# Gate and up products with the tokens as weights, and the down product one four later, in a mixture-of-experts stage

## The chip, the cores and the metric

The kernel runs on one NeuronCore of a Trainium2 chip. The time is that of one execution on the device, in microseconds. Three runs of the kernel before took 3360.93, 3366.95 and 3368.62 us; the median is 3366.95 us.

## What is computed

A block of a transformer on x (2 x 1024 tokens of width 256, float32): a gated delta-rule attention, a layer norm and a residual, then a mixture of 64 experts with 6 of them for each token, a shared expert, a layer norm and a residual. The change touches the routed experts alone:

```python
h = jax.nn.silu(jnp.einsum('ech,ehf->ecf', buf, w_gate)) * jnp.einsum('ech,ehf->ecf', buf, w_up)
out = jnp.einsum('ecf,efh->ech', h, w_down)
...
return jax.ops.segment_sum(gathered * w, tok, num_segments=Tn)
```

`buf` holds up to 48 tokens for each of the 64 experts; H is 256, F is 96.

## The kernel before

The program runs in five blocks one after the other: setup, the delta rule (by far the longest), routing, the experts, and the final sum. Only `experts` (from line 1455) is touched.

The 64 experts are worked off in 16 fours. A four is two pairs: experts q*2, q*2+1 of the lower half (0 to 31) and of the upper half (32 to 63). One pair of a lower and an upper expert shares a tile of 112 rows: 48 tokens of the one in rows 0 to 47, 48 of the other in rows 64 to 111 (`half_rows`). Per four q:

- SP loads the weights: four of `w_gate_up` (line 1488) and two of `w_down` (line 1489), into one of two buffers (q % 2).
- POOL copies the tokens' numbers (line 1510), issues two indirect gathers of their rows into one of four buffers `gathered` (line 1515), and later two indirect adds of the weighted results into tables in DRAM (line 1530).
- TensorE turns the gathered rows (`turn`, line 1566: four transposes), forms the gate and up products (line 1577: 16 matmuls, weights loaded, 48 tokens moving), and the down product (line 1584: four matmuls).
- ACT copies the turned rows to SBUF (line 1601) and takes Silu of the gate product (line 1603).
- DVE multiplies by the up product (line 1614: `hidden`) and scales the down product by the routing weights (line 1618: four instructions, `scaled`).

The order is written out by hand on each engine. TensorE runs up(q), turn(q+1), down(q). POOL issues the gathers of fours 0 to 3 and add(0); then, in a loop, add(q) and the gathers of four q+3:

```python
gather(3, 3)
add(0, 0)
with pool.Fori(1, FOURS // 4) as r:
    for w in range(4):
        add(4 * r + w - 3, (w + 1) % 4)
        gather(4 * r + w, w)
```

add(q) waits until the adds of four q-1 have landed and until the scaling of q is done (`weighted`). SP loads the weights of four q+2 when the down product of q is done (`downed`). In the profile every float32 matmul stands as two records, a transpose as one.

Of the kernel before, what the change touches and what calls it, by code (L numbers as in the profile page):

```python
# [5 lines left out]
ALU = mybir.AluOpType  # L6
ACT = mybir.ActivationFunctionType
# [5 lines left out]
P = 128  # L13
# [1440 lines left out]

def experts(nc, io, k):


    with ExitStack() as ctx:
        def sb(name, shape, dt=F32):
            return ctx.enter_context(nc.sbuf_tensor(name, shape, dt))  # L1460

        ps = [ctx.enter_context(nc.psum_tensor(f"moe_bank{i}", [P, 512], F32)) for i in range(8)]
        w_in = sb("w_gate_up", [P, 2, NTAB, 2, KT, F])
        w_down = sb("w_down", [F, 2, NTAB, H])
        PAIRS = NTAB // 2
# [3 lines left out]
        act_g = sb("act_g", [F, NTAB * CAP])  # L1469
        hidden = sb("hidden", [F, 2, NTAB * CAP])  # L1470
        scaled = sb("scaled", [SLOTS, 4, PAIRS, H])

        half_rows = lambda a: slice(a * HALF, a * HALF + CAP)
        credit = sb("credit", [1, 1])
        s = sems(ctx, nc, "pool_started located " +
                 "turned turn_out upped silued multiplied downed weighted w_in_0 w_in_1 gathered_0 gathered_1 gathered_2 gathered_3 " +
                 " ".join(f"added_{t}" for t in range(NTAB // 2)) + " scaled_cleared")
        FOURS = E // NTAB

        block = ctx.enter_context(nc.Block())  # L1480

        @block.sync
        def _(sp):
            def load(q, h):

                for a in range(2):
                    for j in range(PAIRS):
                        sp.dma_start(w_in[:, h, 2 * a + j], io["w_gate_up"][bass.ds(q * PAIRS + a * (E // 2) + j, 1)].rearrange("o p g k f -> (o p) g k f")).then_inc(s[f"w_in_{h}"], 16)
                    sp.dma_start(w_down[:, h, 2 * a:2 * a + 2], io["w_down"][bass.ds(q * PAIRS + a * (E // 2), PAIRS)].rearrange("e f h -> f e h")).then_inc(s[f"w_in_{h}"], 16)

            for h in range(2):
                load(h, h)
            with sp.Fori(0, FOURS // 2 - 1) as r:
                for h in range(2):
                    sp.wait_ge(s["downed"], 2 * r + h + 1)
                    load(2 * r + 2 + h, h)
            for h in range(2):
                sp.wait_ge(s[f"w_in_{h}"], 16 * (NTAB + 2) * (FOURS // 2))

        @block.gpsimd  # L1500
        def _(pool):
            g = nc.gpsimd

            def gather(q, w):

                if not (isinstance(q, int) and q < 4):
                    used = in_register(pool, q - 3)
                    pool.wait_ge(s["pool_started"], 1)
                    pool.wait_ge(s["weighted"], used)
                g.tensor_copy(at[:, w], k.slots[:, bass.ds(q * PAIRS, PAIRS)]).then_inc(s["located"], 1)  # L1510
                made = in_register(pool, q + 1)
                pool.wait_ge(s["pool_started"], 1)
                pool.wait_ge(s["located"], made)
# [4 lines left out]
            def add(q, w):  # L1518

                done = in_register(pool, q + 1)  # L1520
                if not (isinstance(q, int) and q == 0):
                    landed = in_register(pool, 16 * q)
                    pool.wait_ge(s["pool_started"], 1)
                    for t in range(PAIRS):
                        pool.wait_ge(s[f"added_{t}"], landed)
                else:
                    pool.wait_ge(s["pool_started"], 1)
                pool.wait_ge(s["weighted"], done)
# [4 lines left out]
            g.memset(credit[:], 0.0).then_inc(s["pool_started"], 1)  # L1533
            for q in range(3):
                gather(q, q)

            gather(3, 3)
            add(0, 0)
            with pool.Fori(1, FOURS // 4) as r:
                for w in range(4):  # L1540
                    add(4 * r + w - 3, (w + 1) % 4)
                    gather(4 * r + w, w)
            for q in range(FOURS - 3, FOURS):
                add(q, q % 4)
            for t in range(PAIRS):
                pool.wait_ge(s[f"added_{t}"], 16 * FOURS)

        def per_four(eng, body):
            with eng.Fori(0, FOURS // 2) as r:
                for h in range(2):  # L1550
                    body(2 * r + h, r, h)

        @block.tensor
        def _(pe):
            te = nc.tensor

            def turn(r, w):

                h = w % 2
                landed = in_register(pe, 16 * PAIRS * (r + 1))  # L1560
                pe.wait_ge(s["pool_started"], 1)
                pe.wait_ge(s[f"gathered_{w}"], landed)
# [6 lines left out]
            def body(q, r, w, last=False):  # L1569
                h, r2 = w % 2, 2 * r + w // 2  # L1570
                pe.wait_ge(s[f"w_in_{h}"], 16 * (NTAB + 2) * (r2 + 1))
                pe.wait_ge(s["turn_out"], q + 1)
                for g in range(2):
                    for t in range(NTAB):
                        i = (g * NTAB + t) * CAP
                        for kt in range(KT):
                            mm = te.matmul(ps[2 + h][0:F, i:i + CAP], w_in[:, h, t, g, kt], xgT[:, h, t % 2, kt, half_rows(t // 2)],
                                           start=(kt == 0), stop=(kt == KT - 1))
                mm.then_inc(s["upped"], 1)
                if not last:  # L1580
                    turn(r + w // 3, (w + 1) % 4)
                pe.wait_ge(s["multiplied"], q + 1)
                for t in range(NTAB):
                    mm = te.matmul(ps[4 + h][half_rows(t // 2), (t % 2) * H:(t % 2 + 1) * H], hidden[:, h, t * CAP:(t + 1) * CAP],
                                   w_down[:, h, t], start=True, stop=True)
                mm.then_inc(s["downed"], 1)

            turn(0, 0)
            with pe.Fori(0, FOURS // 4 - 1) as r:
                for w in range(4):  # L1590
                    body(4 * r + w, r, w)
            for w in range(4):
                body(FOURS - 4 + w, FOURS // 4 - 1, w, w == 3)

        @block.scalar
        def _(act):
            a = nc.scalar

            def body(q, r, h):
                act.wait_ge(s["turned"], q + 1)  # L1600
                a.copy(xgT[:, h].rearrange("p t k s -> p (t k s)"), ps[h][:, 0:PAIRS * KT * SLOTS]).then_inc(s["turn_out"], 1)
                act.wait_ge(s["upped"], q + 1)
                a.activation(act_g[:], ps[2 + h][0:F, 0:NTAB * CAP], ACT.Silu).then_inc(s["silued"], 1)

            per_four(act, body)

        @block.vector
        def _(dve):
            v = nc.vector

            def body(q, w):
                h = w % 2
                dve.wait_ge(s["silued"], q + 1)
                v.tensor_tensor(hidden[:, h], ps[2 + h][0:F, NTAB * CAP:2 * NTAB * CAP], act_g[:], ALU.mult).then_inc(s["multiplied"], 1)
                dve.wait_ge(s["downed"], q + 1)
                for t in range(NTAB):
                    a, j = t // 2, t % 2
                    mm = v.tensor_scalar(scaled[half_rows(a), w, j], ps[4 + h][half_rows(a), j * H:(j + 1) * H],
                                         xg[half_rows(a), w, j, bass.ds(H + a * (E // 2) + j + q * PAIRS, 1)], None, ALU.mult)
# [4 lines left out]
            with dve.Fori(0, FOURS // 4) as r:  # L1624
                for w in range(4):
                    body(4 * r + w, w)


def combine(nc, io, k, out):
# [114 lines left out]
```

## Time and profile before

| | us |
|---|---|
| median of three runs | 3366.95 |
| profiled execution | 3359.45 |
| its span in the profile | 3357.7 |
| busy in the span: TensorE / DVE / ACT / POOL | 3066.2 / 2361.8 / 1953.0 / 1797.2 |

The span is what the profiler saw between the first and the last instruction of the profiled execution; its own time is 1.75 us longer. Times in the profile are microseconds from the span's start. The experts' stage lies between about 3137 and 3297 us. Most of the busy time above belongs to the delta rule; the share of an engine in the whole span says nothing of the stage of the change, so views are taken by stretch. A busy TensorE is not TensorE at its peak, since matmuls are pipelined and overlap. The granted clock is the share of 2.4 GHz that TensorE was given.

### The profile page before, as it was taken

The page shows a single profiled execution, that of the slowest core. Times are in us where ns is not written, and L with a number is a line of the kernel's source. Part 1 is how long each engine was busy: PE and PEld are TensorE (multiplying, and loading weights), DVE is VectorE, ACT ScalarE, POOL GpSimd, SP SyncE. Part 2 cuts the span into 40 slices and gives each one's busy share as a digit, 9 for nine tenths or more (in the row PEclk, how much of TensorE's full clock was granted, in tenths as well). Part 3 has the DMA queues.
Part 4 walks back from the last instruction along what each step waited for, and adds up shares of the span by engine and source line. Part 5 has one row for each costly group of instructions (what it writes and reads, how often), then busy time and mean ns, then how long its engine had stood idle before and what let it go on. Part 6 is the DMA issues. An engine that isn't in the chain of part 4 may idle for free. (4 is left out here: it accounts for less than half of the span.)

```text
span 3357.7 us, 150552 instructions
## 1 busy us (share of the span) xinstructions
PE 3066.2 (91%) x57280; PEld 2420.7 (72%) x57280; DVE 2361.8 (70%) x5828; ACT 1953.0 (58%) x5384; POOL 1797.2 (54%) x3922
## 2 busy tenths in 40 slices
PE   3499999999999999999999999999999999965791
PEld 2477777777777777777777777777777777743470
DVE  2377777777777777777777777777777777776424
ACT  2266666666666666666666666666666666652001
POOL 1255556555555556555565555655556555550363
PEclk9699999999999999999999999999999999987655
DMA  9201110011000010001010101000101010111486
GB/s 120 55 15 29 22 28 21 25 22 25 25 25 20 24 26 19 29 16 31 19 31 16 30 19 28 22 25 20 25 25 25 21 25 25 19 27 32 117 200 133
DMA packets 113591, 122.49 MB, mean 36 GB/s; under 512 B 16436, under 2 KB 105492, under 8 KB 113044
## 3 DMA queue, kind: packets, MB, share of 16 engines
q1 hardware_dynamic: 107928, 113.84, 15.3%
q0 software_dynamic: 5632, 8.26, 1.4%
q8 instruction: 16, 0.26, 0.0%
q14 instruction: 15, 0.12, 0.0%
HBM read 103.65 MB, written 17.60 MB: 36 GB/s over the span
## 5 line engine op out<-in xcount | busy, mean ns | idle before, releaser
L868 DVE SCALAR_TENSOR_TENSOR conv<-raw,conv_w,conv 128x256 f32<-128x256 f32 x1560 | 773.7, 503 | 448.2 <-ACT conv L746 411.1
L1101 POOL TENSOR_TENSOR core_ms<-core_ss,q_scale 128x2 f32<-128x2 f32 x256 | 72.7, 284 | 1032.9 <-ACT squares L799 1032.9
L503 PE MATMUL bank<-xT,w_proj 128*128 (+1 forms) x2080 | 563.7, 394 | 45.0 <-DMA w_proj<-in_w_proj 45.0
L786 ACT COPY rounds<-pair_bank 128x768 f32<-128x768 f32 x516 | 409.1, 793 | 247.1 <-PE pair_bank L582 247.1
L920 DVE TENSOR_TENSOR plus_one<-rounds,ident_half 128x256 f32<-128x256 f32 x774 | 410.8, 531 | 198.9 <-ACT rounds L786 188.7
L582 PE MATMUL pair_bank<-rounds 64*64 64x64 f32 x18576 | 457.1, 225 | 3.0 <-ACT rounds L786 3.0
L582 PEld LDWEIGHTS pair_bank<-rounds 64*64 64x64 f32 x18576 | 370.8, 134 | 111.1 <-issue 111.1
L503 PEld LDWEIGHTS bank<-xT,w_proj 128*128 128x128 f32 x2080 | 356.2, 191 | 104.1 <-issue 67.4
L773 ACT ACTIVATE vb<-bank,v_scale 128x128 f32<-128x128 f32 x516 | 161.6, 369 | 439.9 <-PE bank L534 439.9
L582 PE MATMUL pair_bank<-rounds,plus_one 64*64 64x64 f32 x10320 | 282.5, 221 | 22.8 <-DVE plus_one L920 5.3
L653 PE MATMUL bank<-w_out,gated 128*128 128x256 f32 x1024 | 285.8, 401 | 9.1
L503 PE MATMUL bank<-xT,w_z 128*128 (+1 forms) x1032 | 291.3, 405 | 0.0
L1095 POOL TENSOR_TENSOR state_d<-state,s_dec 128x512 f32<-128x512 f32 x256 | 265.5, 1037 | 13.7 <-POOL q_scale L1078 13.6
L582 PEld LDWEIGHTS pair_bank<-rounds,plus_one 64*64 64x64 f32 x10320 | 225.1, 135 | 49.8 <-issue 49.8
L1049 POOL TENSOR_TENSOR rn<-ssq,pow_half 128x8 f32<-128x8 f32 x130 | 235.4, 1810 | 34.6 <-DVE ssq L897 34.6
L805 ACT ACTIVATE core_n<-bank,core_f 128x128 f32<-128x128 f32 x512 | 160.6, 367 | 143.6 <-POOL core_f L1109 143.6
L1087 POOL TENSOR_TENSOR qg<-kkq,e_blk 128x128 f32<-128x128 f32 x516 | 242.8, 501 | 0.0
L746 ACT ACTIVATE conv<-raw,conv_w 128x256 f32<-128x256 f32 x520 | 236.1, 501 | 8.4
L1107 POOL TENSOR_TENSOR core_rs<-core_var,pow_half 128x2 f32<-128x2 f32 x256 | 197.4, 771 | 21.3
L653 PEld LDWEIGHTS bank<-w_out,gated 128*128 128x128 f32 x1024 | 173.4, 189 | 44.9 <-issue 22.9
L503 PEld LDWEIGHTS bank<-xT,w_z 128*128 128x128 f32 x1032 | 174.9, 189 | 37.4 <-issue 22.0
L742 ACT COPY raw<-bank 128x512 f32<-128x512 f32 x260 | 155.2, 597 | 64.4 <-PE bank L503 64.4
(277 smaller groups left out, 6488.3 us busy)
## 6 DMA issues: line engine op xcount, KB each, us to landing
e_blk<-e_rows SPq DMA_DIRECT2D x260, 128.0 KB, 4.0
g_blk<-g_rows SPq DMA_DIRECT2D x262, 64.0 KB, 3.4
w_gate_up<-in_w_gate_up SPq DMA_DIRECT2D x64, 192.0 KB, 3.5
w_proj<-in_w_proj SPq DMA_DIRECT2D x17, 512.0 KB, 4.0
table<-zeros_wide SPq DMA_DIRECT2D x32, 264.0 KB, 9.6
part<-table SPq DMA_DIRECT2D x32, 256.0 KB, 10.5
w_down<-in_w_down SPq DMA_DIRECT2D x32, 192.0 KB, 4.3
w_z<-in_w_proj SPq DMA_DIRECT2D x17, 256.0 KB, 3.0
```

What stands on the lines that cost most here:

```text
L503: mm = te.matmul(bank[bk][:, place * 2 * BLK:(place + 1) * 2 * BLK], w, k.xT[:, kt, bass.ds(rr * 2, 2)].rearrange("p c b i -> p b c i"), s ...
L582: return te.matmul(rounds_out[u_half(o), b, p, out], left(b, p, u_half(h)), right(b, p, u_half(h)), start=True, stop=True)
L653: mm = te.matmul(bank[2][:, 0:H], gated[:, u].rearrange("p b i -> p (b i)"), w_out[:, u], start=(u == 0), stop=(u == 1))
L746: a.activation(conv[:, t], raw[:, t, :, 0:BLK], ACT.Copy, scale=conv_w[:, t, 0:1]).then_inc(s["tap_in"], 1)
L773: mm = a.activation(vb[:, 2 * q + p, b], bank[2][:, (2 + b) * P:(3 + b) * P], ACT.Copy, scale=v_scale[:, p, b:b + 1])
L786: a.copy(rounds[:, i % 2].rearrange("p b s w x -> p b (s w x)"), pair_bank[:, :, 0:6 * C]).then_inc(s["ul_out"], 1)
L868: v.scalar_tensor_tensor(out=conv[:, t], in0=raw[:, t, :, w:w + BLK], scalar=conv_w[:, t, w:w + 1], in1=conv[:, t], op0=ALU.mult, op1=ALU. ...
L920: v.tensor_tensor(plus_one[:].rearrange("p b s x -> p (b s) x"), rounds[:, i % 2, :, :, L_].rearrange("p b s x -> p (b s) x"), k.ident_hal ...
L1049: g.tensor_tensor(rn[:].rearrange("p k s b -> p (k s b)"), ssq[:].rearrange("p k s b -> p (k s b)"), k.pow_half[:], ALU.pow).then_inc(s["r ...
L1087: mm = g.tensor_tensor(qg[:, 2 * q + p, b], twice(kkq[:, q, b, p, 2]), e_blk[:, :, b, p * C:(p + 1) * C], ALU.mult)
L1095: g.tensor_tensor(f(state_d), f(state), s_dec[:, slot].rearrange("p b u -> p (b u)").unsqueeze(2).broadcast_to([P, 2 * B, D]), ALU.mult).t ...
L1107: g.tensor_tensor(core_rs[:], core_var[:], k.pow_half[:, 0:B], ALU.pow).then_inc(s["f_steps"], 1)
```

## The change

It is confined to `experts`, which is written out without loops.

- Gate and up: the turned tokens are now the loaded operand (columns 0 to 63 for the lower expert, 48 for the upper one: `wide_rows`), and the weights of gate and up move, 192 columns at once. The result has tokens in rows and gate and up side by side. Eight matmuls per four instead of 16.
- `hidden` thus has tokens in rows (112 x 192). It is turned by two transposes (`turn_hidden`) into a new pair of banks, and ACT copies the result to `hiddenT`, the loaded operand of the down product.
- TensorE's order is up(q), down(q-1), turn(q+1), turn_hidden(q).
- The loads of `w_gate_up` wait for `upped`, those of `w_down` for `downed`, each with semaphores of its own.
- POOL's order stays: add(q), then the gathers of four q+3.

Cut to its core:

```diff
         @block.sync
-                    sp.wait_ge(s["downed"], 2 * r + h + 1)
-                    load(2 * r + 2 + h, h)
+            for q in range(FOURS):
+                h = q % 2
+                if q >= 2:
+                    sp.wait_ge(s["upped"], q - 1)
+                ...
+                        sp.dma_start(w_in[:, h, 2 * a + j], io["w_gate_up"][e]).then_inc(s[f"w_in_{h}"], 16)
+                if q >= 2:
+                    sp.wait_ge(s["downed"], q - 1)
+                ...
         @block.gpsimd
+            for q in range(4):
+                gather(q)
+            for q in range(FOURS):
+                add(q)
+                if 1 <= q < FOURS - 3:
+                    gather(q + 3)
         @block.tensor
-                for g in range(2):
-                    for t in range(NTAB):
-                        i = (g * NTAB + t) * CAP
-                        for kt in range(KT):
-                            mm = te.matmul(ps[2 + h][0:F, i:i + CAP], w_in[:, h, t, g, kt], xgT[:, h, t % 2, kt, half_rows(t // 2)],
+                for j in range(PAIRS):
+                    for kt in range(KT):
+                        for a in range(2):
+                            mm = te.matmul(ps[2 + h][wide_rows[a], j * 2 * F:(j + 1) * 2 * F], xgT[:, h, j, kt, wide_rows[a]],
+                                           w_in[:, h, 2 * a + j, :, kt], start=(kt == 0), stop=(kt == KT - 1))
                 mm.then_inc(s["upped"], 1)
+            def turn_hidden(q):
+                h = q % 2
+                pe.wait_ge(s["multiplied"], q + 1)
+                for j in range(PAIRS):
+                    mm = te.transpose(ps[6 + h][0:F, j * SLOTS:(j + 1) * SLOTS], hidden[:, h, j], k.ident[0:SLOTS, 0:SLOTS])
+                mm.then_inc(s["hidden_turned"], 1)
+            turn(0)
+            for q in range(FOURS):
+                up(q)
+                if q >= 1:
+                    down(q - 1)
+                if q + 1 < FOURS:
+                    turn(q + 1)
+                turn_hidden(q)
+            down(FOURS - 1)
         @block.scalar
+            take_turned(0)
+            for q in range(FOURS):
+                ...
+                a.activation(act_g[:], ps[2 + h][0:SLOTS, 0:PAIRS * 2 * F].rearrange("p (j g f) -> p j g f", j=PAIRS, g=2)[:, :, 0], ACT.Silu).then_inc(s["silued"], 1)
+                if q + 1 < FOURS:
+                    take_turned(q + 1)
+                act.wait_ge(s["hidden_turned"], q + 1)
+                a.copy(hiddenT[:, h].rearrange("p j s -> p (j s)"), ps[6 + h][0:F, 0:PAIRS * SLOTS]).then_inc(s["hidden_out"], 1)
         @block.vector
+            for q in range(FOURS):
+                ...
+                v.tensor_tensor(hidden[:, h], ...
+                if q >= 1:
+                    scale(q - 1)
+            scale(FOURS - 1)
```

TensorE's order in the steady part, before, with the waits that begin each piece (moe_bank is PSUM; `gathered` stands for turn, `w_gate_up` for up, `w_down` for down):

```order
L1577 MATMUL moe_bank<-gatheredT,w_gate_up 96x48 [waits turn_out,w_in_0]
L1577 MATMUL moe_bank<-gatheredT,w_gate_up 96x48 x15
L1566 MATMUL moe_bank<-ident,gathered 128x112 [waits gathered_1,pool_started]
L1566 MATMUL moe_bank<-ident,gathered 128x112 x3
L1584 MATMUL moe_bank<-w_down,hidden 48x256 [waits multiplied]
L1584 MATMUL moe_bank<-w_down,hidden 48x256 x3
L1577 MATMUL moe_bank<-gatheredT,w_gate_up 96x48 [waits turn_out,w_in_1]
```

And after the change, from the last two matmuls of up(1) on, with line numbers of the changed kernel:

```order
L1553 MATMUL moe_bank<-w_gate_up,gatheredT 64x192
L1553 MATMUL moe_bank<-w_gate_up,gatheredT 48x192
L1572 MATMUL moe_bank<-w_down,hiddenT 48x256 [waits hidden_out,w_down_0]
L1572 MATMUL moe_bank<-w_down,hiddenT 48x256 x3
L1543 MATMUL moe_bank<-ident,gathered 128x112 [waits gathered_2]
L1543 MATMUL moe_bank<-ident,gathered 128x112 x3
L1561 MATMUL moe_bank<-ident,hidden 96x112 [waits multiplied]
L1561 MATMUL moe_bank<-ident,hidden 96x112
L1553 MATMUL moe_bank<-w_gate_up,gatheredT 64x192 [waits turn_out,w_in_0]
```

The down product, which stood behind the turn of the next four, now stands behind the next four's up product, and so behind that four's turn and ACT's copy too.

SP's queue in the steady part, before; one burst of six loads behind one wait:

```order
L1488 ISA [waits downed]
L1488 DMA w_gate_up<-in_w_gate_up 128x384
L1488 ISA
L1488 DMA w_gate_up<-in_w_gate_up 128x384
L1489 ISA
L1489 DMA w_down<-in_w_down 96x2x256
```

And after the change:

```order
L1490 DMA w_gate_up<-in_w_gate_up 128x384 [waits upped]
L1490 DMA w_gate_up<-in_w_gate_up 128x384 x3
L1495 DMA w_down<-in_w_down 96x2x256 [waits downed]
L1495 DMA w_down<-in_w_down 96x2x256
L1490 DMA w_gate_up<-in_w_gate_up 128x384 [waits upped]
```

Two waits per four stand there instead of one, and the loads of one kind wait behind those of the other.

## Rows read from the trace of the kernel before

**Rows 1.** The page: the span, and TensorE's granted clock in 40 slices.
```profile
span 3357.7 us, 150552 instructions
...
PEclk9699999999999999999999999999999999987655
```

**Rows 2.** Busy time by stretch: stretch and length, each engine, clock, DMA share, GB/s.
```profile
core 0: us, PE busy (x) PEld busy (x) DVE busy (x) ACT busy (x) POOL busy (x), PEclk, DMA share, GB/s
3147.00:3293.00 146.00, 129.35 (x704) 103.96 (x704) 33.87 (x80) 13.73 (x32) 78.47 (x72) 0.50 0.71 171
...
3058.00:3061.30 3.30, 3.30 (x7) 1.90 (x7) 3.20 (x4) 1.12 (x3) 0.00 (x0) 0.50 0.00 0
3061.40:3064.70 3.30, 2.81 (x7) 0.82 (x5) 1.26 (x2) 0.46 (x1) 0.00 (x0) 1.00 0.00 0
```

**Rows 3.** Timeline, the first four: start, length, engine, line, operation, idle before it.
```profile
3147.11 0.98 PE L1566 MATMUL moe_bank<-ident,gathered 112*128 112x112 f32 x4 [17.25 <-DMA gathered<-token_rows,slot_rows]
...
3148.13 0.53 ACT L1601 COPY gatheredT<-moe_bank 128x448 f32<-128x448 f32 x1 [58.74 <-PE moe_bank L1566]
...
3148.71 5.36 PE L1577 MATMUL moe_bank<-gatheredT,w_gate_up 128*96 128x48 f32 x32 [0.62 <-ACT gatheredT L1601]
```

**Rows 4.** Timeline, all engines, from the gathers behind A(3) to A(5).
```profile
3189.16 1.07 POOL L1515 DMA_INDIRECT gathered<-token_rows,slot_rows  x1 [0.89 <-POOL slot_rows L1510]
...
3190.19 0.86 SPq L1488 DMA_DIRECT2D w_gate_up<-in_w_gate_up  x2
3190.54 1.03 POOL L1515 DMA_INDIRECT gathered<-token_rows,slot_rows  x1 [0.30 <-DMA table<-scaled,slot_rows]
...
3196.05 0.98 PE L1566 MATMUL moe_bank<-ident,gathered 112*128 112x112 f32 x4 [0.79 <-DMA gathered<-token_rows,slot_rows]
...
3196.96 1.96 PE L1584 MATMUL moe_bank<-w_down,hidden 96*48 96x256 f32 x8
...
3197.42 0.22 PEld L1584 LDWEIGHTS moe_bank<-w_down,hidden 96*48 96x48 f32 x2 [0.21 <-issue]
3197.85 0.22 PEld L1584 LDWEIGHTS moe_bank<-w_down,hidden 96*48 96x48 f32 x2 [0.21 <-issue]
...
3199.11 1.78 DVE L1618 TENSOR_SCALAR scaled<-moe_bank,gathered 48x256 f32<-48x256 f32 x4 [3.10 <-PE moe_bank L1584]
...
3201.81 1.51 POOL L1530 DMA_INDIRECT table<-scaled,slot_rows  x1 [2.17 <-DVE scaled L1618]
```

**Rows 5.** Timeline of POOL: adds of fours 0, 3, 13 and 15.
```profile
3159.73 1.57 POOL L1530 DMA_INDIRECT table<-scaled,slot_rows  x1 [8.29 <-DVE scaled L1618]
3161.60 1.48 POOL L1530 DMA_INDIRECT table<-scaled,slot_rows  x1 [0.30 <-issue]
...
3184.79 1.50 POOL L1530 DMA_INDIRECT table<-scaled,slot_rows  x1 [2.19 <-DVE scaled L1618]
...
3270.27 1.51 POOL L1530 DMA_INDIRECT table<-scaled,slot_rows  x1 [2.34 <-DVE scaled L1618]
...
3286.33 1.45 POOL L1530 DMA_INDIRECT table<-scaled,slot_rows  x1 [4.83 <-DVE scaled L1618]
```

**Rows 6.** Tile `gathered`, POOL, 3190.3 to 3191: issue to landing of the gather at 3190.54.
```profile
DMA to landing us min/median/max: 5.4/5.4/5.4
```

**Rows 7.** The same view, 3149 to 3151: four 3's two gathers, no loads issued since 3143.
```profile
L1515 POOL DMA_INDIRECT gathered<-token_rows,slot_rows x2: 997/1012/1027, 3149.1 to 3150.4; - x2
...
DMA to landing us min/median/max: 3.0/3.5/4.0
```

**Rows 8.** The same view, 3142 to 3144: four 1's two gathers.
```profile
L1515 POOL DMA_INDIRECT gathered<-token_rows,slot_rows x2: 997/1012/1027, 3142.3 to 3143.7; - x2
...
DMA to landing us min/median/max: 7.5/7.7/8.0
```

**Rows 9.** Tile `table`, POOL, 3159 to 3162: the two adds of four 0.
```profile
DMA to landing us min/median/max: 3.5/4.0/4.5
```

More of the change, by code:

```diff
@@ L1460, in sb @@
             return ctx.enter_context(nc.sbuf_tensor(name, shape, dt))
[L1462 to L1465, printed above, removed]
+        PAIRS, FOURS = NTAB // 2, E // NTAB
         at = sb("slot_rows", [SLOTS, 4, PAIRS, 2], U32)
@@ L1468, in experts @@
         xgT = sb("gatheredT", [P, 2, PAIRS, KT, SLOTS])
-        act_g = sb("act_g", [F, NTAB * CAP])
-        hidden = sb("hidden", [F, 2, NTAB * CAP])
+        w_in = sb("w_gate_up", [P, 2, NTAB, 2, KT, F])
+        w_down = sb("w_down", [F, 2, NTAB, H])
+        act_g = sb("act_g", [SLOTS, PAIRS, F])
+        hidden = sb("hidden", [SLOTS, 2, PAIRS, F])
+        hiddenT = sb("hiddenT", [F, 2, PAIRS, SLOTS])
         scaled = sb("scaled", [SLOTS, 4, PAIRS, H])
         half_rows = lambda a: slice(a * HALF, a * HALF + CAP)
[L1474 to L1478, printed above, removed]
+        wide_rows = (slice(0, HALF), slice(HALF, SLOTS))
+        ps = [ctx.enter_context(nc.psum_tensor(f"moe_bank{i}", [P, 512], F32)) for i in range(8)]
+        s = sems(ctx, nc, "located turned turn_out upped silued multiplied hidden_turned hidden_out downed weighted scaled_cleared "
+                          + " ".join(f"{n}_{h}" for n in ("w_in", "w_down") for h in range(2)) + " "
+                          + " ".join(f"gathered_{w}" for w in range(4)) + " " + " ".join(f"added_{t}" for t in range(PAIRS)))
         block = ctx.enter_context(nc.Block())
@@ L1483, in _ @@
         def _(sp):
[L1484 removed]
+            for q in range(FOURS):
+                h = q % 2
+                if q >= 2:
+                    sp.wait_ge(s["upped"], q - 1)
                 for a in range(2):
                     for j in range(PAIRS):
[L1488 to L1498 removed]
+                        e = a * (E // 2) + q * PAIRS + j
+                        sp.dma_start(w_in[:, h, 2 * a + j], io["w_gate_up"][e]).then_inc(s[f"w_in_{h}"], 16)
+                if q >= 2:
+                    sp.wait_ge(s["downed"], q - 1)
+                for a in range(2):
+                    e = a * (E // 2) + q * PAIRS
+                    sp.dma_start(w_down[:, h, 2 * a:2 * a + 2], io["w_down"][e:e + PAIRS].rearrange("e f h -> f e h")).then_inc(s[f"w_down_{h}"], 16)
+            for h in range(2):
+                sp.wait_ge(s[f"w_in_{h}"], 16 * NTAB * (FOURS // 2))
+                sp.wait_ge(s[f"w_down_{h}"], 16 * 2 * (FOURS // 2))
         @block.gpsimd
@@ L1502, in _, with gather @@
             g = nc.gpsimd
[L1504 to L1513, printed above, removed]
+            def gather(q):
+                w = q % 4
+                if q >= 4:
+                    pool.wait_ge(s["weighted"], q - 3)
+                g.tensor_copy(at[:, w], k.slots[:, q * PAIRS:(q + 1) * PAIRS]).then_inc(s["located"], 1)
+                pool.wait_ge(s["located"], q + 1)
                 for t in range(PAIRS):
@@ L1516, in gather, with add @@
                                          bounds_check=TOKENS - 1, oob_is_err=True).then_inc(s[f"gathered_{w}"], 16)
[L1518 to L1523, printed above, removed]
+            def add(q):
+                w = q % 4
+                if q >= 1:
                     for t in range(PAIRS):
[L1525 to L1528, printed above, removed]
+                        pool.wait_ge(s[f"added_{t}"], 16 * q)
+                pool.wait_ge(s["weighted"], q + 1)
                 for t in range(PAIRS):
@@ L1555, in _, with turn @@
             te = nc.tensor
[L1557 to L1562, printed above, removed]
+            def turn(q):
+                h, w = q % 2, q % 4
+                pe.wait_ge(s[f"gathered_{w}"], 16 * PAIRS * (q // 4 + 1))
                 for j in range(PAIRS):
@@ L1579, in body @@
                 mm.then_inc(s["upped"], 1)
-                if not last:
-                    turn(r + w // 3, (w + 1) % 4)
+            def turn_hidden(q):
+                h = q % 2
                 pe.wait_ge(s["multiplied"], q + 1)
-                for t in range(NTAB):
-                    mm = te.matmul(ps[4 + h][half_rows(t // 2), (t % 2) * H:(t % 2 + 1) * H], hidden[:, h, t * CAP:(t + 1) * CAP],
-                                   w_down[:, h, t], start=True, stop=True)
-                mm.then_inc(s["downed"], 1)
@@ L1588, in _, with down @@
[L1588 to L1593, printed above, removed]
+                for j in range(PAIRS):
+                    mm = te.transpose(ps[6 + h][0:F, j * SLOTS:(j + 1) * SLOTS], hidden[:, h, j], k.ident[0:SLOTS, 0:SLOTS])
+                mm.then_inc(s["hidden_turned"], 1)
+            def down(q):
+                h = q % 2
+                pe.wait_ge(s[f"w_down_{h}"], 16 * 2 * (q // 2 + 1))
+                pe.wait_ge(s["hidden_out"], q + 1)
+                if q >= 2:
+                    pe.wait_ge(s["weighted"], q - 1)
+                for j in range(PAIRS):
+                    for a in range(2):
+                        mm = te.matmul(ps[4 + h][half_rows(a), j * H:(j + 1) * H], hiddenT[:, h, j, half_rows(a)],
+                                       w_down[:, h, 2 * a + j], start=True, stop=True)
+                mm.then_inc(s["downed"], 1)
@@ L1609, in _, with scale @@
             v = nc.vector
[L1611 to L1614, printed above, removed]
+            def scale(q):
+                h, w = q % 2, q % 4
                 dve.wait_ge(s["downed"], q + 1)
[L1616 to L1619, printed above, removed]
+                for a in range(2):
+                    for j in range(PAIRS):
+                        e = H + a * (E // 2) + q * PAIRS + j
+                        mm = v.tensor_scalar(scaled[half_rows(a), w, j], ps[4 + h][half_rows(a), j * H:(j + 1) * H],
+                                             xg[half_rows(a), w, j, e:e + 1], None, ALU.mult)
                 mm.then_inc(s["weighted"], 1)
@@ L1623, in _ @@
             dve.wait_ge(s["scaled_cleared"], 1)
-            with dve.Fori(0, FOURS // 4) as r:
-                for w in range(4):
-                    body(4 * r + w, w)
+            for q in range(FOURS):
+                h = q % 2
+                dve.wait_ge(s["silued"], q + 1)
+                if q >= 2:
+                    dve.wait_ge(s["hidden_turned"], q - 1)
+                v.tensor_tensor(hidden[:, h], ps[2 + h][0:SLOTS, 0:PAIRS * 2 * F].rearrange("p (j g f) -> p j g f", j=PAIRS, g=2)[:, :, 1],
+                                act_g[:], ALU.mult).then_inc(s["multiplied"], 1)
+                if q >= 1:
+                    scale(q - 1)
+            scale(FOURS - 1)
 def combine(nc, io, k, out):
```

29 lines of the change are left out of this document (6 added, 23 removed).

## The prediction

> **What bounds the kernel now.** The page gives a span of 3357.7 us and a full TensorE clock until the last tenth [rows 1]. The change lies in that tail, in the experts' stage, so I read the stage first as a whole and then as one turn of its loop. By the busy time by stretch, the stage (3147 to 3293 us) has TensorE busy for 129.35 of 146 us at a granted clock of 0.50, that is 1.2 of 2.4 GHz, with the DMA engines 0.71 busy [rows 2]. TensorE at 89% looks like the bound, and the change halves its largest piece. The timeline says otherwise.
>
> The stage does 16 fours of experts. I follow them by the first indirect add of each, A(q). A(0) is at 3159.73 and A(15) at 3286.33 [rows 5]: 126.6 us for 15 steps, 8.44 each. The order ties them in a ring. POOL issues the gather of four q+3 only behind add(q), and TensorE turns four q+1 ahead of the down product of four q. So A(q) needs the rows of q+1, whose gather was issued behind A(q-2). One turn of the ring is two fours, and A(3) to A(5), 3184.79 to 3201.81, took 17.02 us [rows 4, 5]. Its pieces:
> - the two adds and two gathers on POOL, to the issue of the second gather at 3190.54: 5.75
> - from that issue to its landing: 5.4 [rows 6]
> - to the first transpose at 3196.05: 0.11 (TensorE had idled 0.79 us for this DMA)
> - turn, to the start of the down product at 3196.96: 0.91
> - down, to the start of the scaling on DVE at 3199.11: 2.15
> - scaling 1.78, and to the add 0.92.
>
> These add up to 17.02. TensorE's up product (5.36 us for 32 matmul records, two for each float32 matmul [rows 3]) is not in the ring at all: it runs while the gather is under way.
>
> **The change, part by part.** *Up product.* Before, each of the 32 records loads 96 columns of weights and streams 48: 5.36/32, about 0.17 us each. After, there are 16 records that load 64 or 48 columns and stream 192, and they write two different halves of PSUM's partitions. The down product already has that form: its weights come every 0.43 us in twos (3197.42, 3197.85), and eight records of 256 columns take 1.96 us [rows 4], where eight in single file would take 8 x 0.43 = 3.4. So two halves run side by side. For 192 columns a pair costs 0.43 x 192/256 = 0.32, eight pairs 2.56, with the start 2.6 us. TensorE gains 2.7 us per four, 44 us over the stage.
>
> *Transposes of the hidden rows.* Two per four, 0.98/4, about 0.25 us each with the latency [rows 3]. They follow turn(q+1) and are hidden by ACT's copy of the turned tokens (0.53 [rows 3]). Without that cover each ring turn would pay some 0.4. ACT's copy of the turned hidden rows is half as wide (about 0.4) and ends under the 2.6 us of up.
>
> *The later down product.* The order becomes up(q), down(q-1), turn(q+1), turn_hidden(q), so down(q) now comes behind up(q+1), and that behind turn(q+1). The ring still has two fours, because the gathers keep their place behind the adds, but the up product and ACT's copy are now inside it. From turn to up takes 1.60 us (3147.11 to 3148.71 [rows 3]), then 2.6 of up: 4.20 stand where 0.91 stood, **plus 3.29 us per turn of the ring**.
>
> *Straight-line code.* Register instructions between the scalings and ahead of the adds go. Between 0 and 0.3 us per turn; I take 0.2 off. What fetching of longer code costs no row shows; the straight first gathers run as fast as those in the loop (1.0 each), so I put it at nothing.
>
> *Weights.* The same bytes. The w_gate_up loads wait for `upped`, but in SP's queue they stand behind the w_down loads that wait for `downed`, so each burst of six still starts with the scaling (3190.19 before [rows 4]), and a buffer is refilled more than one four ahead of its use. Nothing waits for it, but the burst shares the DMA engines with the gather.
>
> *The landing, d.* With nothing else under way a gather lands in 3.0 us [rows 7], the low bound; behind the two bursts of the start it took 7.5 to 8.0 [rows 8], the high bound; with a burst started between the two gathers, 5.4 [rows 6]. After the change two fours run at TensorE's pace (down 1.7, to up 1.6, up 2.6: 5.9 us) and then wait for rows. The second one's scaling, and with it its burst, starts 5.9 behind the first one's, 3.2 behind A(q); before it was 5.4 (3190.19 against 3184.79). The 5.4 us of landing are nearest; since a part of the burst will be past, I take 5.0.
>
> *The clock.* One ring turn has some 12 us (2 x 5.9) of nearly gapless TensorE work and then a wait of several us. In the stretch 3058 to 3061.3 TensorE was busy throughout at 0.50, and in the next its clock was 1.00 [rows 2]; so it may rise in the second half of such a stretch and fall in the wait. The first four of the pair, which is the one in the ring, then runs mostly at the low level. Bounds: nothing, or its TensorE pieces halved, 2.5 us (0.35 of turn, 1.3 of up, 0.85 of down). I take 0.5.
>
> **Sum.** Ring: 17.02 - 5.4 + 3.29 - 0.2 - 0.5 + 5.0 = 19.2 us per two fours. Start: up(0) at 3148.71, then up 2.6, turn(1) to up(1) 1.6, up(1) 2.6, 2.15, 1.78, 0.92, and 0.4 for gather(1), which lands at 3151.6 (8.0 behind its issue [rows 8]): A(0) = 3160.7. A(1) waits until add(0) has landed: 1.87 to its second half, 3.5 to 4.5 of landing [rows 9], 0.92; about 6.5, A(1) = 3167.2. Then six turns, 115.2: A(13) = 3282.4. The last two adds have no gather between them and wait for the landing, 6.5 each (8 before): A(15) = 3295.4, against 3286.33: **plus 9.1 us**. What follows the last add is untouched. The profiled execution took 3359.45 us, which gives 3368.5; the median of the three runs is 3366.95, 7.5 higher, and on it I predict **3376 us**. Without help of the clock it is +15 with d at 5.4, +30 at 8.0 and 0 at 3.0.
>
> **Rivals.**
> - *TensorE's saving comes through (faster).* For: TensorE is the busiest engine of the stage, and its work per four falls from about 8 us (5.36 + 0.98 + 1.96 less the overlapping ends) to 5.9. Against: its work was outside the ring. It decides only if the ring gets below POOL's own floor, two adds and two gathers with their waits (5.75 + 1.03 + 0.92 = 7.7 per four, 15.4 per turn). That needs the full clock in the whole ring (-2.5 instead of -0.5) and a landing near 3.2: 17.02 - 5.4 + 3.29 - 0.2 - 2.5 + 3.2 = 15.4. Then A(15) = 3167.2 + 92.4 + 13 = 3272.6, 14 us less: 3353. Chance 0.11.
> - *No difference.* Either the clock stays high with d = 5.0 (ring 17.2, A(15) = 3283.4, -3), or the bursts pass before the gathers and d = 3.5 (ring 17.7, 3286.4, 0). For: DMA work per us falls when the period grows. Against: rows 6 and 8. 3364 to 3367, to 3373 with a mixture. Chance 0.33.
> - *The halves of up don't run side by side* (same bank, different halves; but down does just that). Up takes 5.1, the ring 21.7, 15 us more: 3391. Chance 0.06.
>
> The Trainium skill (TensorE: Matmul & The Clock Gate, "Why this matters for your kernels") says that sustained matmul work lifts the throttle and that idle gaps between bursts bring it back. Rows 2 agree with the first half; no row of this stage shows the second. By the lift alone the sum would be that of the second rival, by both that of the forecast.
>
> **How the numbers follow.** The forecast, a ring of 18.9 to 20.5 us and +7 to +17, has 0.50. A measurement here can tell about 0.2%, 7 us, from no change. Slower: 0.50 + 0.06 = 0.56; the same 0.33; faster 0.11. The range, 3360 to 3392, holds the forecast, the no-difference cases and the side-by-side failure; it leaves out the faster rival and the end of d = 8.0.
>
> **What would show it.** Right: adds in pairs, some 7.7 and 11.5 us apart, with about 19 us from A(q) to A(q+2); TensorE idle before each second turn until a gather lands, for 5 us or more and not 0.8; TensorE busy far below 89% in the stage; up at 2.6 us at 1.2 GHz; hidden transposes and ACT's second copy with nobody waiting. Wrong: adds evenly 7.7 apart with POOL never waiting for `scaled` (the first rival); a clock of 1.00 through most of the stage (the second); up records in single file (the third); a wait for w_gate_up or w_down ahead of a matmul, which I put at nothing.

## The result and the profile after

| | before | after |
|---|---|---|
| median of the runs compared, us | 3365.69 (10 runs) | 3376.11 (10 runs) |
| ratio after to before | | 1.0033, 95% interval 1.0023 to 1.0044 |
| profiled execution, us | 3359.45 | 3371.78 |
| its span, us | 3357.7 | 3370.0 |
| A(0), A(15) | 3159.73, 3286.33 | 3161.74, 3297.88 |
| A(0) to A(15) | 126.60 | 136.14 |

The change makes the kernel 0.33% slower; 3376 us was forecast. The medians differ by 10.4 us, the two profiled executions by 12.3. Of the 12.3 us between the two spans, 9.5 lie between A(0) and A(15). The rest is small: the first gather is issued 1.4 us later (3138.67 before, 3140.09 now), from there to A(0) it takes 0.6 more, and what follows A(15) 0.75 more.

The page's span and granted clock [rows 1]:

```profile
span 3370.0 us, 149717 instructions
...
PEclk8699999999999999999999999999999999978765
```

The stage as a whole, by the busy time by stretch, in the columns of [rows 2]; below it three stretches of one turn of the ring:

```profile
3147.00:3300.00 153.00, 75.68 (x480) 48.69 (x480) 33.93 (x80) 17.86 (x48) 78.55 (x73) 0.67 0.67 165
...
3188.70:3199.60 10.90, 1.99 (x22) 1.27 (x18) 2.12 (x5) 0.33 (x1) 7.31 (x7) 0.69 0.85 224
3199.70:3206.40 6.70, 6.36 (x33) 4.02 (x34) 0.79 (x3) 1.10 (x3) 3.13 (x4) 0.50 0.39 73
3206.50:3213.20 6.70, 2.79 (x29) 1.84 (x27) 3.35 (x8) 1.10 (x3) 3.41 (x4) 1.00 0.87 240
```

TensorE was busy for 129.35 of 146 us [rows 2] and is now busy for 75.68 of 153. Its busy time in the stage went down by 41%, and the stage became longer. The waits of TensorE in the same stretch say where the work went. First after (engine and what it wanted, the releaser: us in all, times, longest):

```profile
PE moe_bank L1543 <- DMA gathered<-token_rows,slot_rows: 74.6, 11, 17.3
PE moe_bank L1553 <- ACT gatheredT L1592: 6.0, 14, 0.7
PE moe_bank L1553 <- DMA w_gate_up<-in_w_gate_up: 2.5, 1, 2.5
```

And the first line of the same view before:

```profile
PE moe_bank L1566 <- DMA gathered<-token_rows,slot_rows: 22.6, 7, 17.2
```

The longest of each is the start, which both have. Without it the wait for gathered rows grew from 5.4 to 57.3 us. Nearly all of the 54 us that TensorE no longer works it now spends waiting for rows that were not asked for any sooner.

One turn of the ring, A(3) to A(5), which answers to [rows 4, 5], in the timeline of all engines:

```profile
3188.66 1.50 POOL L1521 DMA_INDIRECT table<-scaled,slot_rows  x1 [3.58 <-DVE scaled L1614]
...
3194.35 1.03 POOL L1511 DMA_INDIRECT gathered<-token_rows,slot_rows  x1 [0.30 <-issue]
...
3199.70 1.01 PE L1543 MATMUL moe_bank<-ident,gathered 112*128 112x112 f32 x4 [9.01 <-DMA gathered<-token_rows,slot_rows]
...
3201.42 2.80 PE L1553 MATMUL moe_bank<-w_gate_up,gatheredT 128*64 128x192 f32 x16 [0.34 <-ACT gatheredT L1592]
...
3204.00 1.92 PE L1572 MATMUL moe_bank<-w_down,hiddenT 96*48 96x256 f32 x8
...
3205.97 1.78 DVE L1614 TENSOR_SCALAR scaled<-moe_bank,gathered 48x256 f32<-48x256 f32 x4 [0.99 <-PE moe_bank L1572]
...
3207.44 1.51 PE L1553 MATMUL moe_bank<-w_gate_up,gatheredT 128*64 128x192 f32 x16 [0.52 <-ACT gatheredT L1592]
...
3208.65 1.51 POOL L1521 DMA_INDIRECT table<-scaled,slot_rows  x1 [4.69 <-DVE scaled L1614]
```

The landing of the two gathers behind A(3), A(4), A(5) and A(7), by the view of the tile `gathered` around 3194, 3203, 3214 and 3232; the turns followed here run through the odd ones:

```profile
DMA to landing us min/median/max: 5.3/5.4/5.6
...
DMA to landing us min/median/max: 2.9/3.0/3.1
...
DMA to landing us min/median/max: 4.4/4.8/5.2
...
DMA to landing us min/median/max: 3.6/4.7/5.7
```

The turn takes 19.99 us and adds up like the turn of the kernel before: 5.69 on POOL to the issue of the second gather, 5.3 until it lands, 0.05 to the first transpose, 1.72 from turn to up, 2.58 from up to down, 1.97 from down to the scaling, 2.68 to the add. Before, the same list had 0.91 in the place of 1.72 + 2.58. TensorE had idled 9.01 us when the rows came. The bracket of the last row shows the other side: POOL waits 4.69 us for the scaling, where it waited 2.17 [rows 4].

Not every turn is that long. POOL's first adds, and those that begin and end the last turns [rows 5], with the view of the tile `table` for add(0) [rows 9]:

```profile
3161.74 1.57 POOL L1521 DMA_INDIRECT table<-scaled,slot_rows  x1 [9.04 <-DVE scaled L1614]
3163.61 1.48 POOL L1521 DMA_INDIRECT table<-scaled,slot_rows  x1 [0.30 <-issue]
3171.10 1.47 POOL L1521 DMA_INDIRECT table<-scaled,slot_rows  x1 [6.01 <-DMA table<-scaled,slot_rows]
...
3281.74 1.51 POOL L1521 DMA_INDIRECT table<-scaled,slot_rows  x1 [0.30 <-issue]
...
3291.71 1.47 POOL L1521 DMA_INDIRECT table<-scaled,slot_rows  x1 [6.67 <-DVE scaled L1614]
...
3297.88 1.45 POOL L1521 DMA_INDIRECT table<-scaled,slot_rows  x1 [2.94 <-issue]
```
```profile
DMA to landing us min/median/max: 5.5/6.1/6.7
```

A(1) = 3171.10 to A(13) = 3281.74 are six turns: 18.44 us each on average, from 16.85 to 20.10. The pairs of steps that were forecast, 7.7 and 11.5 us, show only weakly: from an odd add to the next even one it took 7.2 to 9.8 us, from an even one to the next odd one 7.1 to 12.7.

### The profile page after: what moved, and what is told of

The parts are those of the page before. It is cut to its first block and busy times, and to the rows that moved or that the text cites. A ratio compares the mean times of both kernels' runs of the same rounds, so it can differ in the third digit from the quotient of the medians.

```text
span 3370.0 us, 149717 instructions
## 1 busy us (share of the span) xinstructions
PE 3012.0 (89%) x57056; PEld 2366.7 (70%) x57056; DVE 2365.9 (70%) x5828; ACT 1959.4 (58%) x5400; POOL 1801.2 (53%) x3921
## 6 DMA issues: line engine op xcount, KB each, us to landing
part<-table SPq DMA_DIRECT2D x32, 256.0 KB, 10.2
```

## The experiments

There are two questions. Is it the ring of gathers that turned less work into more time, and do the terms of the sum hold? A run's stage below is its A(0) to A(15), and "the ring's landing" is that of the second gather of each turn. Runs of one group were compared with the kernel before on the same chip: e1 to e4 with a median of 3366.6 us for it, e5, e6, e8 and e9 with 3366.38, e7 and e10 with 3362.63.

**e3: straight-line code alone.** The kernel before with its loops written out and nothing else.

> The kernel before, written out without loops: same products, same order on each engine. Theory: no ring is changed, so within 3 us of before, fours 8.4 us apart. Rival (the longer code is fetched more slowly, or the loads or semaphores of straight-line code cost something): up to 10 us more than before.

3365.98 us, ratio 0.9996 (0.9986 to 1.0006), stage 126.63 against 126.60. Writing the loops out costs and saves nothing that these runs could tell, to about 0.1%. Differences larger than that between the kernels below are not the code's form.

**e1: the wide products without the late down product.** The changed kernel, split weight loads included, but the down product stays in its own four:

```diff
                 up(q)
-                if q >= 1:
-                    down(q - 1)
+                turn_hidden(q)
                 if q + 1 < FOURS:
                     turn(q + 1)
-                turn_hidden(q)
-            down(FOURS - 1)
+                down(q)
```

(ACT and DVE in the matching order.)

> The changed kernel with one order undone: TensorE runs up(q), turn_hidden(q), turn(q+1), down(q), so that the down product comes in its own four again; the wide up product, the turned hidden rows and the straight-line code stay. Theory (the ring from gather to gather became longer because the up product and ACT's copy came into it): both leave the ring, its turn is about 11.3 us plus a landing of 3.0 to 5.4, 15.4 (POOL's floor) to 16.7 for two fours instead of some 18.4 after the change, so 3 to 9 us less than before the change, A(0) to A(15) 118 to 124 us. Rival (straight-line code, or the wide form with its extra transposes and loads, costs the time): still about 10 us more than before.

3357.9 us, ratio 0.9974 (0.9965 to 0.9983), stage 118.74. So the change without the late down product is a gain, and the delay of the down product turns it into a loss: 17.4 us of stage, against 6 x 3.29 = 19.7 by the sum's price for the ring. How much of the gain the products gave and how much the split loads was not taken apart.

**e2: the ring taken out.** The changed kernel with gathers asked for one four earlier (`at` gets eight buffers in place of four):

```diff
                 add(q)
-                if 1 <= q < FOURS - 3:
-                    gather(q + 3)
+                if q < FOURS - 4:
+                    gather(q + 4)
```

> The changed kernel, but POOL issues the gathers of four q+4 behind add(q), not those of q+3 (the token numbers get eight buffers, so that nothing else waits). TensorE's order stays as changed. Theory: the ring now spans three fours, so its turn of 18 to 26 us no longer binds; what binds is POOL (7.7 us per four) or the landing of an add ahead of the next one (6.3 to 9.4 us). 12 steps of about 8 and 3 of 6.5, A(0) to A(15) about 115 us, 8 to 14 us less than before the change. Rival (straight-line code or the new form costs the time): still about 10 us more than before.

3351.66 us, ratio 0.9960 (0.9947 to 0.9973), stage 113.54. One change on POOL takes 22.6 us from the stage of the changed kernel, with every product and the late down product in place; the time fell by 14.9 us against the kernel before, a little more than the 8 to 14 expected. This shows that the late down product costs time only together with the old place of the gathers.

**e4: the late down product alone.** The kernel before, without loops, with the order up(q), down(q-1), turn(q+1), its narrow products and its one burst of six loads behind `downed`.

> The kernel before, written out without loops, with one part of the change alone: TensorE runs up(q), down(q-1), turn(q+1). The narrow up product of 5.2 us stays. Theory: up and ACT's copy come into the ring, 17.0 - 0.9 + 1.6 + 5.2 = 22.9 us for two fours, six turns of 5.9 us more: 28 to 40 us more than before, with TensorE idle for a gather in every second four. Rival (the later down product costs nothing, the cost lies in the new form): 0 to 5 us more than before.

3448.98 us, ratio 1.0245 (1.0229 to 1.0260), stage 203.67: far more than the ring can give. TensorE's waits from 3165 to 3265:

```profile
PE moe_bank L1550 <- DMA w_down<-in_w_down: 41.2, 7, 6.3
```

In every four TensorE waits some 6 us for weights. With the down product late, `downed` comes only behind the next four's up product, and the six loads start one four too late. This run moved two things, the ring and the weights, and its size tells nothing of the ring. The next two take them apart.

**e6: the late down product alone, with the loads of the change.** e4 with `w_gate_up` waiting for `upped`, `w_down` for `downed`, each with its own semaphores.

> The narrow gate and up products of before with the down product one four later, and the weights loaded as in the change: w_gate_up behind upped, w_down behind downed, each with its own semaphores. This is e4 without its late weights. Theory (ring of gathers): the ring per two fours is the changed kernel's 18.4 us plus 2.6 us, since up takes 5.4 in place of 2.8 inside it: 21 to 23 us, A(0) to A(15) in 150 to 160 us, 3390 to 3405 us. Rival (the late weights are not mended by the split, or something else paces at 14 us): 200 us, 3449 as e4. Rival (TensorE's own work paces and the ring does not matter): 8.0 us a step, 121 to 127 us, 3362 to 3367.

3394.28 us, ratio 1.0083 (1.0067 to 1.0098), stage 151.34, in steps of 8.8 and 12.1 to 12.9, 21.0 to 21.8 per turn. The gathers, 3165 to 3285:

```profile
DMA to landing us min/median/max: 2.9/3.0/4.4
```

The weight waits are gone, and a longer ring than the changed kernel's is left, as forecast. The line above takes all gathers together; the ring's landings, the second gathers behind A(1), A(3) and so on to A(11), were 4.2, 3.8, 3.6, 4.4, 3.9 and 3.6 us. Each turn less its landing is 17.25 to 17.37 us. The prediction's own pieces give 17.02 + 1.6 + 5.36 - 0.91 - 5.4 = 17.67 for it. So the turns differ by their landing and hardly by anything else, and the pieces are 0.3 to 0.4 too long.

**e7: the changed kernel with one wait for all loads.**

```diff
                 if q >= 2:
-                    sp.wait_ge(s["upped"], q - 1)
+                    sp.wait_ge(s["downed"], q - 1)
...
-                if q >= 2:
-                    sp.wait_ge(s["downed"], q - 1)
```

> The changed kernel with one edit in SP's queue: all six loads of a four wait for downed, none for upped. With the later down product that signal comes one four later, right behind the up product of the four before the one that needs the weights. Theory (the separate wait on upped is what keeps the weights off the path, as e4 and e6 suggest): TensorE waits for w_gate_up in nearly every four, some 3 to 5 us, the steps grow to an even 10 to 11.2 us (2.8 of up, 2.0 of down, 5.2 to 6.4 until the loads have landed, by e4), A(0) to A(15) in 146 to 163 us, 3386 to 3403 us. Rival (with the shorter up product the ring of gathers is longer than this wait and hides it): pairs of steps of 18 to 19 us as in the changed kernel, 136 us, 3376.

3389.44 us, ratio 1.0076 (1.0053 to 1.0099), stage 148.51, in even steps of 9.8 to 10.8. TensorE's waits from 3165 to 3265:

```profile
PE moe_bank L1551 <- DMA w_gate_up<-in_w_gate_up: 37.5, 10, 5.9
PE moe_bank L1541 <- DMA gathered<-token_rows,slot_rows: 10.4, 8, 1.5
```

TensorE waits for weights in ten of ten fours, and for gathers hardly. The separate wait on `upped` is worth 12.4 us of stage in the changed kernel. The prediction put the weights at nothing; that holds only with this split.

**e8: the landing.** The changed kernel without the weight loads of fours 2 to 15.

> The changed kernel without the weight loads of fours 2 to 15 (every four uses the weights of fours 0 and 1; 14/16 of the experts' weights are left out). Theory: the second gather and the adds then land in about 3.0 and 3.5 us instead of 2.9 to 5.7 and 3.5 to 6.7, the ring falls from 18.4 to about 17.1 us, A(1) comes 6.5 behind A(0) instead of 9.4, A(0) to A(15) in 118 to 124 us, 3358 to 3364 us. Rival (the landing is not set by the loads): 136 us, 3376. Rival (the gap between narrow landing and ring is on POOL or TensorE): between the two, 129 to 133 us, with landings at 3.0.

3358.81 us, ratio 0.9982 (0.9972 to 0.9991), stage 120.6, A(1) 6.2 behind A(0), then steps of 7.0 and 9.6 to 10.0: 16.9 a turn on average. Landing of the adds, then of the gathers:

```profile
DMA to landing us min/median/max: 3.5/3.6/4.2
```
```profile
DMA to landing us min/median/max: 2.9/2.9/3.4
```

With the sum's formula and d = 2.9 the turn is 17.1 and A(1) comes 6.5 behind A(0). So the terms other than d hold together within some 0.3 us, and without the bursts of weights nearly nothing is left of what a landing takes beyond 2.9 us (gathers) and 3.5 us (adds). So stripped of its bursts, the changed kernel takes 7.6 us (0.2%) less than the kernel before, which has its own: what the bursts do to the landings is more than the whole loss.

**e9: the kernel before with the gathers one four earlier** (e3 with e2's edit).

> The kernel before without loops (as e3), narrow products and all, with each gather asked for four fours ahead instead of three. TensorE had 5.3 us of waits for gathers in 14 fours. Theory: the ring goes, TensorE becomes the bound with 8.0 us of work per four (the shorter of the two alternating steps of the kernel before), A(0) to A(15) in 113 to 121 us, about 3353 to 3361 us (6 to 13 less than before), and slower than e2 (3351.7), since the wide products matter only now. Rival (the wide products are worth nothing even then, POOL paces): 113.5 us as in e2, 3352. Rival (the ring was not what bound the kernel before): 126.6 us, 3366.

3360.75 us, ratio 0.9984 (0.9975 to 0.9993), stage 123.0, all steps between 8.1 and 8.9. The stretch from 3165 to 3265, in the columns of [rows 2]:

```profile
3165.00:3265.00 100.00, 97.76 (x539) 78.88 (x539) 25.38 (x60) 10.31 (x24) 62.23 (x59) 0.50 0.84 208
```

The stage is 2 us longer than the upper end expected, the time within its range. With the narrow products the ring was worth only 3.6 us of stage, because TensorE's 8.1 us per four stands right behind it (8.44 per four in the kernel before). The wide products (e2) are worth another 9.5 (e5: 10.2), but only once the ring is out of the way.

**e5 and e10: towards a better kernel.** e5 is e1 with e2's edit; e10 also lets gathers and adds read their offsets from the slots' table itself, without POOL's copies:

```diff
-                g.tensor_copy(at[:, q % 8], k.slots[:, q * PAIRS:(q + 1) * PAIRS]).then_inc(s["located"], 1)
-                pool.wait_ge(s["located"], q + 1)
```

> The changed kernel with the down product back in its own four (as e1) and with each gather asked for four fours ahead instead of three (as e2). In e1 TensorE still sat idle 34 us for gathered rows, 6.5 us before every second turn, so theory (the ring of gathers was e1's limit) expects the even pace of POOL's own work, steps of 7.0 to 7.6 us, A(0) to A(15) in 108 to 114 us and about 3350 us, at or just under e2's 3351.7. Rival (in its own four the down product waits for Silu, the product, the turn of the hidden rows and ACT's copy, about 2.5 us of gaps per four on TensorE, and that was e1's limit): steps stay near 7.9, 118 us, 3357 as in e1.

> e5 without POOL's copies of the tokens' numbers: gathers and adds take their offsets from the table of slots itself. Each copy and the wait for its end took 0.67 and 0.83 us of POOL per four. Theory (POOL's own instructions pace e5, 7.0 us in its short steps): the steps fall towards 6.1 to 6.5, where an add waits for the landing of the one before it, A(0) to A(15) in 96 to 106 us instead of 112.8, and 3333 to 3341 us. Rival (the landings, lengthened by the bursts of weights, or TensorE with its gaps pace e5): steps stay near 7.5, 108 to 113 us, 3343 to 3348.

e5: 3347.3 us, ratio 0.9952 (0.9938 to 0.9965), stage 112.84, within what was expected, and this beats both kernels. The reason expected with it, an even pace of POOL's own work at 7.0 to 7.6 us a step, did not hold: four of the 15 steps are 7.0 us with no wait on POOL, the others before the last three are 7.4 to 8.9. e10: 3348.39 us, ratio 0.9955 (0.9938 to 0.9971), stage 109.94: the expected 96 to 106 did not come, the rival held. The adds' landing in e5 (3165 to 3285) and e10 (3165 to 3265):

```profile
DMA to landing us min/median/max: 3.5/4.1/7.4
```
```profile
DMA to landing us min/median/max: 3.5/4.9/7.1
```

An add waits for the one before it to land, and with bursts of weights that takes up to 7 us. In e5, 11 of the 15 later adds were issued 0.8 to 0.9 us behind that landing; the other four are the steps of 7.0 us. In e10 POOL gave up work and the landings got longer; its instructions were not the pace of most steps. That the landings are is read from these traces; neither kernel was run without its loads.

The stages side by side, in us:

| | narrow products | wide products |
|---|---|---|
| down in its own four | 126.6 (before) | 118.7 (e1) |
| down a four later | 151.3 (e6) | 136.1 (after) |
| down in its own four, gathers earlier | 123.0 (e9) | 112.8 (e5) |
| down a four later, gathers earlier | not run | 113.5 (e2) |

In the second row the wide products save 15.2 us. There up is a piece of the ring, and six turns of 5.36 - 2.80 give 15.4. The near agreement is in part luck: the six turns saved 16.8, and the steps before and behind them took 1.6 back. With wide products and the gathers earlier, the place of the down product no longer matters (0.7 us).

## Why the prediction was right

*The bound.* That the changed kernel waits for the ring through POOL's gathers is shown by e2 (the ring goes, the time falls) and by e1 against after (only the ring's contents differ). For the kernel before, e9 shows it too, but by a narrow margin: without the ring its stage is 3.6 us shorter, and then TensorE is the limit. "TensorE looks like the bound" was nearly right there.

*Up product and turn.* 2.6 us were forecast for up at 1.2 GHz from the down product's records [rows 4]; it is 2.80, and 2.58 to the start of down. From turn to up 1.6 were forecast [rows 3], 1.72 measured. The two halves run side by side, since single file was to take 5.1; the third rival is out.

*Cover of the hidden transposes and of ACT's second copy.* It held: TensorE waits 0.34 us (at most 0.7) for the turned tokens between turn and up, and in the list of its waits none is for `hidden` or `hiddenT`.

*Straight-line code.* I took 0.2 us off each turn; e3's stage shows nothing to take. But the turn shown above, with its TensorE pieces all at the low clock, is 19.99 - 5.3 = 14.69 us without its landing, 0.2 below the pieces (17.02 - 5.4 + 3.29 = 14.91), and e6's turns are 0.3 to 0.4 below theirs. So the pieces were that much too long; whether for the code's form stays open.

*Weights at nothing.* Once it failed. Up(3) waited:

```profile
3163.04 0.35 PE L1561 MATMUL moe_bank<-ident,hidden 112*96 112x112 f32 x2
3165.94 2.82 PE L1553 MATMUL moe_bank<-w_gate_up,gatheredT 128*64 128x192 f32 x16 [2.54 <-DMA w_gate_up<-in_w_gate_up]
```

Up(2) and up(3) come 5.6 us apart here, since the first fours' rows are all there; the refill of four 2 stands just ahead of that of four 3 in SP's queue. After that no such wait stands in the list. The argument "a buffer is refilled more than one four ahead of its use" was right, and e7 shows what it is worth.

*The landing, d.* The step that was mis-sized. The second gathers of the six turns landed in 2.9 to 5.7 us, on average 4.2; I took 5.0, and this term alone is worth 6 x 0.8 = 4.8 us. With 4.2 the ring is 18.4, and 18.44 was measured. The reason given, that a part of the burst is past when the gather goes, is borne out by the six gathers themselves (issue and landing on POOL, first load of the last burst on SP):

| behind | last burst begun | second gather issued | us between | landing, us |
|---|---|---|---|---|
| A(1) | 3169.79 | 3176.74 | 6.95 | 2.9 |
| A(3) | 3190.72 | 3194.35 | 3.63 | 5.3 |
| A(5) | 3209.84 | 3214.36 | 4.52 | 4.4 |
| A(7) | 3231.76 | 3232.76 | 1.00 | 5.7 |
| A(9) | 3248.07 | 3252.85 | 4.78 | 4.0 |
| A(11) | 3262.21 | 3270.61 | 8.40 | 2.9 |

The longer ago the burst, the shorter the landing, and e8 shows that without bursts 2.9 to 3.0 is left. I took one distance for all turns; the bursts came 1 to 8 us ahead.

*Start and end.* Also mis-sized, the other way. A(1) came 9.4 and not 6.5 behind A(0): add(0) landed in 5.5 to 6.7 us where [rows 9] had 3.5 to 4.5, because it now goes beside a burst; e8, without bursts, has 6.2. The last two steps took 16.1 and not 13.0: add(14) waited 6.67 us for the scaling, so it was not yet paced by the landing; the last step, 6.17, was. The scaling was late for want of rows. Turn(15) waited for a gather behind A(12), the one issued at 3280.40, and up(15) and down(14) stand behind it:

```profile
3280.40 1.03 POOL L1511 DMA_INDIRECT gathered<-token_rows,slot_rows  x1 [0.30 <-issue]
```
```profile
3283.32 1.01 PE L1543 MATMUL moe_bank<-ident,gathered 112*128 112x112 f32 x4 [4.52 <-DMA gathered<-token_rows,slot_rows]
...
3287.63 1.39 PE L1572 MATMUL moe_bank<-w_down,hiddenT 96*48 96x256 f32 x8
```

A(12) to A(14) is one more turn of the ring, 17.03 us, which the sum left out: with no gather between the last two adds it let the landing alone pace both.

*How these add up.* Forecast 134.7 from A(0) to A(15), measured 136.1: the start +2.9, six turns -4.6, the end +3.1. That the total came so close is in part luck: with the six turns as measured and the start and the end as forecast it would have been 130, only 3.5 us more than before. The time was forecast 9.1 us above a median of 3366.95; it came 10.4 above one of 3365.69.

*The clock.* Forecast: low in the first half of a turn, high in the second, 0.5 us gained. The three stretches above show the levels as forecast: 0.50 while TensorE works off the first four behind its wait (up 2.80), 1.00, 2.4 GHz, for the next (up 1.51). In that turn the ring's own pieces all run in the slow half and gain nothing. In the four later turns its down product took 1.03 to 1.61 us and not 1.92, so part of it ran faster; over six turns the ring less its landing is 18.44 - 4.2 = 14.24, 0.45 below the turn shown. The 0.5 was about right on average. The rule of the Trainium skill (TensorE: Matmul & The Clock Gate, "Why this matters for your kernels") that gaps bring the throttle back agrees with these rows: 9.01 us idle, then 0.50. Its other half, sustained work lifting it, fits the third stretch but not e9, below. A row of the stage itself stood against it when the prediction was made: 129.35 of 146 us busy at 0.50 [rows 2].

*The rivals.* The saving coming through (faster) needed the ring below POOL's floor. It came with the gathers moved (e2, e5) and, smaller, with the down product in its own four (e1), but not with the change as it is. The floor itself was put too high: 7.7 us per four counts 0.92 us from the scaling to the add, and steps without a wait on POOL took 7.0 (e5, e8). No difference needed a high clock in the ring or d near 3.5; the ring's clock was mostly 0.50 and its landing 4.2. e8, with landings of 2.9 because the loads are left out, came out 7.6 us under the time before.

## What to carry over

When the busiest engine is relieved, look first for a ring: follow one resource from the instruction that asks for it, through all that must happen, back to the next time it is asked for, and count which pieces the change puts inside. In this kernel a step moved one round later was free only when what it releases (gathers and weight buffers, through `weighted`, `downed` and `upped`) was asked for earlier as well; the change did that for the weights (e7 shows the price of not doing it) and not for the gathers. With gathers asked for earlier, both orders of the down product are faster than the kernel before (e2, e5).

## What the runs showed that was not expected

- In e9 TensorE was busy for 97.76 of 100 us on narrow float32 products, and the granted clock was 0.50, 1.2 GHz; in the changed kernel, busy for half of the stage, it was granted 0.67. Here it was not the busier engine that got the higher clock. The section of the Trainium skill named above would have the first one lifted. What separates the two was not tried.
- e1's stage is 7.9 us shorter than before although up is outside its ring, with turns of 14.7 to 17.3 us. How much of that is clock, how much landing and how much the split loads was not taken apart.
- An indirect add and an indirect gather that take 3.5 and 2.9 us alone (e8) take up to 7.4 and 6.5 beside bursts of weight loads (e5, both). In e5 and e10 most adds follow the landing of the one before them, so by these traces the landings and not the work of any one engine pace most of the stage.
